# A scan's matmuls with high weights merged over both parts of its state, with a VectorE reduction and a later tanh

## The chip, the cores and the metric

The kernel runs on one core of a Trainium2 chip. The metric is the device time of one execution in microseconds (us), here the median of several runs. The core has five engines that run their own instruction streams and meet only at semaphores: TensorE (PE, with its weight loads PEld), VectorE (DVE), ScalarE (ACT), GpSimd (POOL) and SyncE (SP, which here only issues DMAs).

## The reference, cut to what matters

Input x is 8 sequences of 512 time steps with 256 features. Four layers follow, each added to its input: a gating of x (which in this kernel reduces to a scale), a mixture of experts for each token (one shared gated unit in two halves and eight experts with two chosen by a router), an LSTM over time, and a second scan over time. The last two are what matters here:

```
# LSTM cell, for each of 512 steps
A = xw_t + prev_h @ Wh
i, f, o = sigmoid(A[:, 0:256]), sigmoid(A[:, 256:512]), sigmoid(A[:, 512:768])
g = tanh(A[:, 768:1024])
next_c = f * prev_c + i * g
next_h = o * tanh(next_c)
...
# last scan, for each of 512 steps
gate = sigmoid(h @ Wh.T + z_t @ Wz.T + b)
h_new = tanh(h * leak + gate * z_t)
```

z_t is the sum of the LSTM's output and its input, so the last scan can follow the LSTM at some distance.

## The kernel before

The feature dimension lies on the 128 partitions in KD = 2 tiles, the batch of B = 8 in the columns. Everything is one loop over `s`, the LSTM's time step, in every engine's stream (`for s in range(BEGIN, END + 1)`); the work of one step is written out by hand in the order in which each engine is to do it. The last scan runs LAG = 11 steps behind the LSTM (`scan = s - LAG`), so the steps 11 to 511 hold both, and 11 steps at the end hold the scan alone. Matrix work that isn't recurrent is cut into pieces and put behind the recurrent matmuls of each step by the table PIECES (`fill(s)`): a chunk of 16 steps has its expert matmuls (`up`, `down`), the LSTM's input products (`gate_tile`) and the scan's (`scan_inputs`, for PART = 8 steps at a time). So the pattern repeats every 16 steps.

Precision: float32 values are held as two float16 parts, high and low, and a product is high weights times high part, low weights times high part, and high weights times low part. The LSTM's state lies in `h_both`, with both parts side by side, so that its high weights meet both in one matmul of 16 columns (`high_weights`, two groups of sums, one per part) and its low weights the high part in one of 8 columns (`low_weights`). A VectorE reduction (`summed`, L685) adds the two groups. The scan's state lies in `s_hi` and `s_lo`; its three products all add into one group `scan_ps`, 12 matmuls of 8 columns per step.

One step of each engine, as far as it is touched:

- TensorE: low weights of f, i and g; high weights of f (`f_done`), then of i and g (`ig_done`); the scan's 8 matmuls on `s_hi` and, behind a wait for `s_lo_ready`, 4 on `s_lo` (`s_done`); o's 8 matmuls (`o_done`); the fill.
- VectorE: `early` work (a moe sum, a split); reductions of f and of i and g; `late` work; `parts` (L702); reduction of o; the cell's sum (L708); `route_step` (the router's small instructions, in some steps); the scan's `gated` (L713) and `s_pre` (L718); `h_both`'s high part (L727), `h` (L729), its low part (L733).
- ScalarE: tanh of i, g and f (L461); the scan's tanh `s_gate` (L465), straight from PSUM; tanh of o (L470); tanh of the cell (L473); the scan's new state as `s_hi` (L477) and `s_hist` (L478).
- GpSimd: `s_lo` (L408) and `leaked` (L410), and some larger work.

Of the kernel before, what the change touches and what calls it, by code (L numbers as in the profile page):

```python
# [7 lines left out]
ALU = mybir.AluOpType  # L8
# [3 lines left out]
B, T, D = 8, 512, 256  # L12
# [85 lines left out]
def wait(eng, sem, count):  # L98
    if count > 0:
        eng.wait_ge(sem, count)  # L100


def build(nc, x, cond, vec_cols, L0_W1, L0_W2, router_W, router_b, w1, w3, w2, W1e, W2e,
          Wx, Wh, bias_rows, L3_W, out):
    with ExitStack() as ctx:
        def sb(name, shape, dt=F32):
            return ctx.enter_context(nc.sbuf_tensor(name, shape, dt))

        def pb(name, shape):
# [94 lines left out]
        gated = sb("gated", [P, KD, B])  # L204
        leaked = sb("leaked", [P, KD, B])
        s_pre = sb("s_pre", [P, KD, B])
        s_hi = sb("s_hi", [P, 2, KD, B], F16)
        s_lo = sb("s_lo", [P, 2, KD, B], F16)
        s_hist = sb("s_hist", [P, 2, KD, PART, B])
        y = sb("y", [P, 2, KD, PART, B])  # L210

# [3 lines left out]
        fo_ps = [pb(f"fo_ps{r}", [P, 2, 4, PTOK]) for r in range(2)]  # L215
        up_ps = [pb(f"up_ps{r}", [P, 4, TOK]) for r in range(2)]
        tok_ps = pb("tok_ps", [P, 512])
        scan_ps = pb("scan_ps", [P, KD, PTOK])

        w_cond, w_gate, w_vecs, w_bias = sem("w_cond"), sem("w_gate"), sem("w_vecs"), sem("w_bias")  # L220
        w_router = sem("w_router")
# [25 lines left out]
        parts_done, cell_done, tanh_done = sem("parts_done"), sem("cell_done"), sem("tanh_done")  # L247
        hi_ready, h2_ready, lo_ready = sem("hi_ready"), sem("h2_ready"), sem("lo_ready")
        z_ready, z_split, scan_in_done = sem("z_ready"), sem("z_split"), sem("scan_in_done")
        s_done, s_sig, s_gated, s_pre_done = sem("s_done"), sem("s_sig"), sem("s_gated"), sem("s_pre_done")  # L250
        s_hi_ready, s_lo_ready, leaked_ready = sem("s_hi_ready"), sem("s_lo_ready"), sem("leaked_ready")
        s_hist_ready = sem("s_hist_ready")
        y_ready = sem("y_ready")
# [79 lines left out]
        def _(pool):  # L333
# [12 lines left out]
            pool.wait_ge(s_hi_ready, 1)  # L346
            pool.tensor_tensor(h_both[:, 0, :, 1, :], cond2[:, :, :], h_both[:, 0, :, 0, :], ALU.subtract)\
                .then_inc(lo_ready, 1)
            pool.tensor_tensor(s_lo[:, 0], condT[:, :, :], s_hi[:, 0], ALU.subtract).then_inc(s_lo_ready, 1)
            pool.tensor_tensor(leaked[:, :, :], condT[:, :, :], leak[:, :, :], ALU.mult).then_inc(leaked_ready, 1)  # L350

            def split_biases():
# [21 lines left out]
            for s in range(BEGIN, END + 1):  # L374
                if s == base(0):
                    split_biases()
                scan = s - LAG
                for c, v in live(s):
                    if v == X1_SPLIT_AT:
                        pool.wait_ge(x1_high, c + 1)  # L380
                        pool.tensor_tensor(x1_p[1][:, c % 2], x1T[:, c % 3], x1_p[0][:, c % 2], ALU.subtract)\
                            .then_inc(x1_low, 1)
                    if v == X2_AT:
                        pool.wait_ge(x2_high, c + 1)
                        pool.tensor_tensor(x2_p[1][:, :, :], x2T[:, c % 2], x2_p[0][:, :, :], ALU.subtract)\
                            .then_inc(x2_low, 1)
                p = part_at(s, Z_AFTER)
                if p is not None:
                    pool.wait_ge(z_ready, p + 1)
                    pool.tensor_tensor(z_p[1][:, :, :], z[:, p % 2].rearrange("p k t b -> p k (t b)"),  # L390
                                       z_p[0][:, :, :], ALU.subtract).then_inc(z_split, 1)
                p = part_at(s, Y_AFTER)
                if p is not None:
                    wait(pool, y_stored[p % 2], 16 * (p // 2))
                    pool.wait_ge(s_hist_ready, PART * (p + 1))
                    pool.tensor_tensor(y[:, p % 2].rearrange("p k t b -> p (k t b)"),
                                       z[:, p % 2].rearrange("p k t b -> p (k t b)"),
                                       s_hist[:, p % 2].rearrange("p k t b -> p (k t b)"), ALU.add)\
                        .then_inc(y_ready, 1)
                for c, v in live(s):  # L400
                    if v == POW_AT:
                        pool.wait_ge(logits_ready, c + 1)
                        pool.tensor_tensor(exp_neg[:, :], euler[:, :], neg_logits[:, :], ALU.pow)\
                            .then_inc(exp_ready, 1)
                if 0 <= scan < T - 1:
                    was = s_hist[:, scan // PART % 2, :, scan % PART, :]
                    pool.wait_ge(s_hist_ready, scan + 1)
                    pool.tensor_tensor(s_lo[:, (scan + 1) % 2], was, s_hi[:, (scan + 1) % 2], ALU.subtract)\  # L408
                        .then_inc(s_lo_ready, 1)
                    pool.tensor_tensor(leaked[:, :, :], was, leak[:, :, :], ALU.mult).then_inc(leaked_ready, 1)  # L410

        @block.scalar
        def _(act):
# [20 lines left out]
            for s in range(BEGIN, END + 1):  # L434
# [22 lines left out]
                if 0 <= s < T:  # L457
# [2 lines left out]
                    act.wait_ge(f_summed, s + 1)  # L460
                    act.activation(now[:, 0:3 * HB], gate_sums[:, s % 2, 0:3 * HB], ACT.Tanh, scale=0.5 / SCALE)\  # L461
                       .then_inc(igf_act, 1)
                if 0 <= scan < T:
                    act.wait_ge(s_done, scan + 1)
                    act.activation(s_gate[:, :, :],  # L465
                                   scan_ps[:, :, scan % PART * B:(scan % PART + 1) * B], ACT.Tanh,
                                   scale=0.5 / SCALE).then_inc(s_sig, 1)
                if 0 <= s < T:
                    act.wait_ge(o_summed, s + 1)
                    act.activation(now[:, 4 * HB:5 * HB], gate_sums[:, s % 2, 3 * HB:4 * HB], ACT.Tanh,  # L470
                                   scale=0.5 / SCALE).then_inc(o_act, 1)
                    act.wait_ge(cell_done, s + 1)
                    act.activation(tanh_c[:, :], then[:, 3 * HB:4 * HB], ACT.Tanh, scale=0.5).then_inc(tanh_done, 1)  # L473
                if 0 <= scan < T:
                    act.wait_ge(s_pre_done, scan + 1)
                    if scan < T - 1:
                        act.activation(s_hi[:, (scan + 1) % 2], s_pre[:, :, :], ACT.Tanh).then_inc(s_hi_ready, 1)  # L477
                    act.activation(s_hist[:, scan // PART % 2, :, scan % PART, :], s_pre[:, :, :], ACT.Tanh)\  # L478
                       .then_inc(s_hist_ready, 1)

        @block.vector
        def _(dve):
# [14 lines left out]
            dve.wait_ge(w_cond, 16)  # L497
            link(dve.tensor_scalar(cond2[:, :, :], condT[:, :, :], 2.0, None, ALU.mult))
            dve.tensor_copy(h_both[:, 0, :, 0, :], cond2[:, :, :]).then_inc(hi_ready, 1)
            dve.tensor_copy(s_hi[:, 0], condT[:, :, :]).then_inc(s_hi_ready, 1)  # L500
# [187 lines left out]
            for s in range(BEGIN, END + 1):  # L688
# [10 lines left out]
                if 0 <= s < T:  # L699
                    pairs = now[:, 0:4 * HB].rearrange("p (a x) -> p a x", a=2)  # L700
                    dve.wait_ge(igf_act, s + 1)
                    dve.scalar_tensor_tensor(out=parts[:, :, :], in0=pairs[:, :, 0:HB], scalar=1.0,  # L702
                                             in1=pairs[:, :, HB:2 * HB], op0=ALU.add, op1=ALU.mult)\
                       .then_inc(parts_done, 1)
                    dve.wait_ge(o_done, s + 1)
                    summed(slice(3 * HB, 4 * HB), fo_ps[half], slice(2, 4), s).then_inc(o_summed, 1)
                    dve.wait_ge(parts_done, s + 1)
                    dve.scalar_tensor_tensor(out=then[:, 3 * HB:4 * HB], in0=parts[:, 1], scalar=0.5,  # L708
                                             in1=parts[:, 0], op0=ALU.mult, op1=ALU.add).then_inc(cell_done, 1)
# [27 lines left out]
        def _(pe):  # L737
# [44 lines left out]
            def scan_inputs(p):  # L782
                if p == 0:
                    pe.wait_ge(w_low, len(SPLITS))
                pe.wait_ge(z_split, p + 1)
                wait(pe, s_sig, PART * p)
                for o in range(KD):
                    add(scan_ps[:, o, :], bias_parts[:, :], pick_tok[:, 4 * KD + o], start=(o == 0))
                    for k in range(KD):
                        ins = add_split(scan_ps[:, o, :], [w[:, KD + k, P * o:P * (o + 1)] for w in leak_p],  # L790
                                        [a[:, k] for a in z_p])
                ins.then_inc(scan_in_done, 1)

# [76 lines left out]
            for s in range(BEGIN, END + 1):  # L870
# [27 lines left out]
                if 0 <= scan < T:  # L898
                    s_at = scan % PART * B
                    pe.wait_ge(s_hi_ready, scan + 1)  # L900
                    for o in range(KD):
                        for k in range(KD):
                            for w in leak_p:
                                add(scan_ps[:, o, s_at:s_at + B], w[:, k, P * o:P * (o + 1)], s_hi[:, scan % 2, k, :])
                    pe.wait_ge(s_lo_ready, scan + 1)
                    for o in range(KD):
                        for k in range(KD):
                            ins = add(scan_ps[:, o, s_at:s_at + B], leak_p[0][:, k, P * o:P * (o + 1)],
                                      s_lo[:, scan % 2, k, :])
# [56 lines left out]
```

## Time and profile before

| | us |
|---|---|
| median of 3 runs | 1368.64 (1364.4 to 1370.61) |
| profiled execution | 1364.12 |
| its span, first to last instruction | 1362.2 |
| TensorE busy | 1266.1 (93%) |
| VectorE busy | 1166.8 (86%) |
| ScalarE busy | 696.2 (51%) |
| GpSimd busy | 365.0 (27%) |
| mean granted TensorE clock | 0.968 |

A busy share says how long an engine had an instruction under way, not that the kernel waited for it. Small instructions overlap in the records of one engine: the next one starts before the one ahead has ended. So the distance between two starts (the pitch) is what an instruction takes from the engine, and its duration is what those wait who need its result.

### The profile page before, as it was taken

The numbers are of one execution on the slowest core, as the hardware profiler recorded it, in microseconds if no ns is written. First come the engines' busy times: TensorE is split into PE (matmuls) and PEld (weight loads), VectorE is DVE, ScalarE is ACT, GpSimd is POOL, SyncE is SP. The second block draws the span as 40 slices with busy tenths as digits, with TensorE's granted clock in tenths as the row PEclk, the third lists the DMA queues.
The fourth block names the chain that finished last, engine by engine and source line by source line (L and its number), as shares of the span: only waits on it lengthen the run. The fifth ranks groups of instructions, "written<-read, shape, count | busy, mean of one in ns | idle before, by whom it ended". The sixth has DMA issues, their size and how long they took to land.

```text
span 1362.2 us, 82383 instructions
## 1 busy us (share of the span) xinstructions
PE 1266.1 (93%) x33812; PEld 1167.0 (86%) x33812; DVE 1166.8 (86%) x6800; ACT 696.2 (51%) x3748; POOL 365.0 (27%) x1269
## 2 busy tenths in 40 slices
PE   4799999999999999999999999999999999999974
PEld 3689888888888889988888898889889888889873
DVE  5888888888888888888888888888888888888863
ACT  3545555555555555555555555555555555555543
POOL 3112222222322222222222232222223222222222
PEclk8999999999999999999999999999999999999955
DMA  8000000000000000000000000000000000000000
GB/s 281 6 8 12 12 6 12 12 10 12 12 10 8 12 10 12 12 12 6 11 12 10 12 12 10 8 12 12 10 12 12 9 9 12 6 7 8 7 5 8
DMA packets 34633, 22.67 MB, mean 17 GB/s; under 512 B 19280, under 2 KB 33232, under 8 KB 34256
## 3 DMA queue, kind: packets, MB, share of 16 engines
q1 hardware_dynamic: 33024, 17.31, 4.4%
q8 instruction: 265, 4.34, 1.3%
q14 instruction: 112, 0.92, 0.2%
q10 hardware_dynamic: 1232, 0.10, 0.1%
HBM read 13.20 MB, written 4.19 MB: 13 GB/s over the span
## 4 chain that ended last, share of the span: by engine, by line
DVE 49%; PE 40%; issue 7%; ACT 2%; SPq 1%; DMA 1%; DVEq 0%; POOLq 0%
PE fo_ps L758 11%; DVE gate_sums L685 11%; PE ig_ps L758 10%; PE tok_ps L758 8%; DVE hid_lo L670 7%; DVE moe_sum L591 6%; PE scan_ps L758 6%; PE up_ps L758 5%; DVE h_both L727 4%; DVE parts L702 4%; DVE gated L713 3%; DVE s_pre L718 2%; DVE hid L606 2%; DVE h L729 1%; SPq L299 1%
## 5 line engine op out<-in xcount | busy, mean ns | idle before, releaser
L408 POOL TENSOR_TENSOR s_lo<-s_hist,s_hi 128x16 f16<-128x16 f32 x511 | 114.7, 225 | 891.5 <-ACT s_hist L478 891.5
L758 PE MATMUL fo_ps<-h_both,Wh_lo 128*128 128x8 f16 x4096 | 254.9, 168 | 53.5 <-DVE h_both L727 42.8
L758 PEld LDWEIGHTS fo_ps<-h_both,Wh_lo 128*128 128x128 f16 x4096 | 175.6, 96 | 123.3 <-DVE h_both L727 109.1
L461 ACT ACTIVATE cell_gates<-gate_sums 128x48 f32<-128x48 f32 x512 | 124.4, 243 | 294.6 <-DVE gate_sums L685 290.8
L758 PE MATMUL fo_ps<-h_both,Wh_hi 128*128 128x16 f16 x4096 | 250.6, 169 | 0.7 <-DVE h_both L733 0.4
L685 DVE TENSOR_REDUCE gate_sums<-fo_ps 128x16 f32<-128x32 f32 x1024 | 191.0, 187 | 69.7 <-PE fo_ps L758 63.9
L470 ACT ACTIVATE cell_gates<-gate_sums 128x16 f32<-128x16 f32 x512 | 110.5, 216 | 198.3 <-DVE gate_sums L685 198.3
L758 PE MATMUL up_ps<-x_hi,W1e_hi 128*128 128x128 f16 x1024 | 191.1, 220 | 3.6 <-DVE hid L606 3.6
L758 PE MATMUL up_ps<-x_lo,W1e_hi 128*128 128x128 f16 x1024 | 191.0, 220 | 0.0
L758 PE MATMUL up_ps<-x_hi,W1e_lo 128*128 128x128 f16 x1024 | 191.0, 220 | 0.0
L758 PE MATMUL ig_ps<-h_both,Wh_hi 128*128 128x16 f16 x4096 | 176.5, 169 | 0.0
L758 PEld LDWEIGHTS fo_ps<-h_both,Wh_hi 128*128 128x128 f16 x4096 | 175.1, 96 | 1.2 <-DVE h_both L733 1.0
L758 PE MATMUL ig_ps<-h_both,Wh_lo 128*128 128x8 f16 x4096 | 175.0, 166 | 0.0
L758 PE MATMUL scan_ps<-s_hi,leakW_hi 128*128 128x8 f16 x2048 | 162.7, 166 | 9.5 <-ACT s_hi L477 9.5
L477 ACT ACTIVATE s_hi<-s_pre 128x16 f16<-128x16 f32 x511 | 110.3, 216 | 109.1 <-DVE s_pre L718 88.9
L758 PE MATMUL scan_ps<-s_hi,leakW_lo 128*128 128x8 f16 x2048 | 162.3, 166 | 0.0
L758 PE MATMUL tok_ps<-W2e_hi,hid_hi 128*128 128x256 f16 x512 | 139.5, 272 | 5.4 <-issue 4.5
L670 DVE TENSOR_TENSOR hid_lo<-hid,hid_hi 128x256 f16<-128x256 f32 x320 | 139.3, 443 | 3.5 <-ACT hid L452 1.3
L758 PE MATMUL tok_ps<-W2e_lo,hid_hi 128*128 128x256 f16 x512 | 139.7, 273 | 0.0
L758 PE MATMUL tok_ps<-W2e_hi,hid_lo 128*128 128x256 f16 x512 | 139.6, 273 | 0.0
L758 PEld LDWEIGHTS ig_ps<-h_both,Wh_lo 128*128 128x128 f16 x4096 | 139.1, 96 | 0.0
L758 PEld LDWEIGHTS ig_ps<-h_both,Wh_hi 128*128 128x128 f16 x4096 | 139.0, 96 | 0.0
(163 smaller groups left out, 4589.7 us busy)
## 6 DMA issues: line engine op xcount, KB each, us to landing
x_in<-x_dram SPq DMA_DIRECT2D x32, 128.0 KB, 2.5
out_dram<-y SPq DMA_DIRECT2D x64, 64.0 KB, 2.0
W1e_sb<-W1e_dram SPq DMA_DIRECT2D x4, 512.0 KB, 8.9
W2e_sb<-W2e_dram SPq DMA_DIRECT2D x4, 512.0 KB, 9.0
w_sb<-w_dram SPq DMA_DIRECT2D x3, 512.0 KB, 7.1
Wx_sb<-Wx_dram SPq DMA_DIRECT2D x1, 1024.0 KB, 8.9
Wh_sb<-Wh_dram SPq DMA_DIRECT2D x1, 1024.0 KB, 10.8
gateW<-L_W_dram SPq DMA_DIRECT2D x2, 256.0 KB, 3.2
```

The costliest lines, as they stand in the source:

```text
L408: pool.tensor_tensor(s_lo[:, (scan + 1) % 2], was, s_hi[:, (scan + 1) % 2], ALU.subtract)\
L461: act.activation(now[:, 0:3 * HB], gate_sums[:, s % 2, 0:3 * HB], ACT.Tanh, scale=0.5 / SCALE)\
L470: act.activation(now[:, 4 * HB:5 * HB], gate_sums[:, s % 2, 3 * HB:4 * HB], ACT.Tanh, scale=0.5 / SCALE).then_inc(o_act, 1)
L477: act.activation(s_hi[:, (scan + 1) % 2], s_pre[:, :, :], ACT.Tanh).then_inc(s_hi_ready, 1)
L591: ins = dve.scalar_tensor_tensor(out=moe_sum[:, :], in0=got, scalar=combine[:, c % 2, q - SHARED:q - SHARED + 1], in1=moe_sum[:, :], op0=A ...
L606: return dve.scalar_tensor_tensor(out=to[:, (UNITS * c + q) % 3], in0=glu_tmp[:, q, :], scalar=0.5 / SCALE ** 2, in1=up_ps[q][:, 2:4, :].r ...
L670: dve.tensor_tensor(hid_p[1][:, r], hid[:, r], hid_p[0][:, r], ALU.subtract)\
L685: return dve.tensor_reduce(gate_sums[:, s % 2, to].rearrange("p (j b) -> p j b", b=B), ps[:, :, tiles, at:at + B].rearrange("p a j b -> p ...
L702: dve.scalar_tensor_tensor(out=parts[:, :, :], in0=pairs[:, :, 0:HB], scalar=1.0, in1=pairs[:, :, HB:2 * HB], op0=ALU.add, op1=ALU.mult)\
L713: dve.scalar_tensor_tensor(out=gated[:, :, :], in0=s_gate[:, :, :], scalar=1.0, in1=z[:, scan // PART % 2, :, scan % PART, :], op0=ALU.add ...
L727: dve.scalar_tensor_tensor(out=h_both[:, (s + 1) % 2, :, 0, :], in0=o, scalar=1.0, in1=tc, op0=ALU.add, op1=ALU.mult).then_inc(hi_ready, 1)
L758: return mm(to, w, a, start=start, stop=True, skip_group_check=True)
```

## The change

The scan's state gets the layout of the LSTM's: `s_both` holds both parts side by side. Its low weights meet the high part in 4 matmuls of 8 columns, its high weights both parts in 4 matmuls of 16 columns, which write two groups of sums. VectorE adds the groups into `s_sums` by a reduction placed behind o's. ScalarE's tanh of the scan reads `s_sums`, and stands behind o's tanh instead of ahead of it. The wait of the next `scan_inputs` moves from the tanh to the reduction.

```
-        s_hi = sb("s_hi", [P, 2, KD, B], F16)
-        s_lo = sb("s_lo", [P, 2, KD, B], F16)
+        s_both = sb("s_both", [P, 2, KD, 2, B], F16)
+        s_sums = sb("s_sums", [P, KD, B])
...
-        scan_ps = pb("scan_ps", [P, KD, PTOK])
+        scan_ps = pb("scan_ps", [P, 2, KD, PTOK])
...  (ScalarE)
-                if 0 <= scan < T:
-                    act.wait_ge(s_done, scan + 1)
-                    act.activation(s_gate[:, :, :],
-                                   scan_ps[:, :, scan % PART * B:(scan % PART + 1) * B], ACT.Tanh,
-                                   scale=0.5 / SCALE).then_inc(s_sig, 1)
                 if 0 <= s < T:
                     act.wait_ge(o_summed, s + 1)
                     act.activation(now[:, 4 * HB:5 * HB], gate_sums[:, s % 2, 3 * HB:4 * HB], ACT.Tanh,
                                    scale=0.5 / SCALE).then_inc(o_act, 1)
+                if 0 <= scan < T:
+                    act.wait_ge(s_summed, scan + 1)
+                    act.activation(s_gate[:, :, :], s_sums[:, :, :], ACT.Tanh, scale=0.5 / SCALE).then_inc(s_sig, 1)
+                if 0 <= s < T:
                     act.wait_ge(cell_done, s + 1)
                     act.activation(tanh_c[:, :], then[:, 3 * HB:4 * HB], ACT.Tanh, scale=0.5).then_inc(tanh_done, 1)
...  (VectorE)
                     summed(slice(3 * HB, 4 * HB), fo_ps[half], slice(2, 4), s).then_inc(o_summed, 1)
+                if 0 <= scan < T:
+                    s_at = scan % PART * B
+                    dve.wait_ge(s_done, scan + 1)
+                    dve.tensor_reduce(s_sums[:, :, :],
+                                      scan_ps[:, :, :, s_at:s_at + B].rearrange("p a o b -> p o b a"), AX.X, ALU.add)\
+                       .then_inc(s_summed, 1)
+                if 0 <= s < T:
                     dve.wait_ge(parts_done, s + 1)
...  (TensorE)
-                wait(pe, s_sig, PART * p)
+                wait(pe, s_summed, PART * p)
...
                     for o in range(KD):
                         for k in range(KD):
-                            for w in leak_p:
-                                add(scan_ps[:, o, s_at:s_at + B], w[:, k, P * o:P * (o + 1)], s_hi[:, scan % 2, k, :])
+                            add(scan_ps[:, 0, o, s_at:s_at + B], leak_p[1][:, k, P * o:P * (o + 1)],
+                                s_both[:, scan % 2, k, 0, :])
                     pe.wait_ge(s_lo_ready, scan + 1)
                     for o in range(KD):
                         for k in range(KD):
-                            ins = add(scan_ps[:, o, s_at:s_at + B], leak_p[0][:, k, P * o:P * (o + 1)],
-                                      s_lo[:, scan % 2, k, :])
+                            ins = add(scan_ps[:, :, o, s_at:s_at + B], leak_p[0][:, k, P * o:P * (o + 1)],
+                                      s_both[:, scan % 2, k])
```

GpSimd's `s_lo` (L408) and ScalarE's `s_hi` (L477) write into `s_both` instead, otherwise unchanged.

## Rows read from the trace of the kernel before

**Rows 1.** The page: busy us, share of the span and instructions of each engine.
```profile
PE 1266.1 (93%) x33812; PEld 1167.0 (86%) x33812; DVE 1166.8 (86%) x6800; ACT 696.2 (51%) x3748; POOL 365.0 (27%) x1269
```
**Rows 2.** Waits, 200 to 1200 us: us in total, times, longest.
```profile
PEld fo_ps L758 <- DVE h_both L727: 77.1, 221, 0.7
DVE gate_sums L685 <- PE fo_ps L758: 46.0, 124, 1.1
PE fo_ps L758 <- DVE h_both L727: 24.1, 74, 0.5
```
**Rows 3.** The page: shares of the chain that ended last, by engine.
```profile
DVE 49%; PE 40%; issue 7%; ACT 2%; SPq 1%; DMA 1%; DVEq 0%; POOLq 0%
```
**Rows 4.** VectorE's timeline, one plain step: start us, us, engine, line, operation.
```profile
608.97 0.18 DVE L685 TENSOR_REDUCE gate_sums<-fo_ps 128x16 f32<-128x32 f32 x1
609.08 0.17 DVE L708 SCALAR_TENSOR_TENSOR cell_gates<-parts 128x16 f32<-128x16 f32 x1
609.17 0.17 DVE L713 SCALAR_TENSOR_TENSOR gated<-s_gate,z 128x16 f32<-128x16 f32 x1
609.38 0.17 DVE L718 SCALAR_TENSOR_TENSOR s_pre<-gated,leaked 128x16 f32<-128x16 f32 x1
609.61 0.18 DVE L727 SCALAR_TENSOR_TENSOR h_both<-cell_gates,tanh_c 128x16 f16<-128x16 f32 x1
...
610.44 0.19 DVE L685 TENSOR_REDUCE gate_sums<-fo_ps 128x16 f32<-128x32 f32 x1
```
**Rows 5.** ScalarE's timeline in the same step.
```profile
608.66 0.17 ACT L465 ACTIVATE s_gate<-scan_ps 128x16 f32<-128x16 f32 x1
609.18 0.21 ACT L470 ACTIVATE cell_gates<-gate_sums 128x16 f32<-128x16 f32 x1 [0.35 <-DVE gate_sums L685]
609.30 0.20 ACT L473 ACTIVATE tanh_c<-cell_gates 128x16 f32<-128x16 f32 x1
```
**Rows 6.** TensorE's timeline: the scan's first matmul, then o's.
```profile
600.63 0.17 PE L758 MATMUL scan_ps<-s_hi,leakW_hi 128*128 128x8 f16 x1
...
600.93 0.24 PE L758 MATMUL fo_ps<-h_both,Wh_lo 128*128 128x8 f16 x4
601.03 0.24 PE L758 MATMUL fo_ps<-h_both,Wh_hi 128*128 128x16 f16 x4
```
**Rows 7.** VectorE's timeline, a step with TensorE late.
```profile
624.91 0.18 DVE L727 SCALAR_TENSOR_TENSOR h_both<-cell_gates,tanh_c 128x16 f16<-128x16 f32 x1
...
625.90 0.19 DVE L685 TENSOR_REDUCE gate_sums<-fo_ps 128x16 f32<-128x32 f32 x1
```
**Rows 8.** Timeline of the end, the scan alone: its tanh, then `gated`.
```profile
1345.36 0.18 ACT L465 ACTIVATE s_gate<-scan_ps 128x16 f32<-128x16 f32 x1 [0.66 <-PE scan_ps L758]
1345.57 0.18 DVE L713 SCALAR_TENSOR_TENSOR gated<-s_gate,z 128x16 f32<-128x16 f32 x1 [1.23 <-ACT s_gate L465]
```
**Rows 9.** VectorE's timeline, from o's reduction to `h_both` in two routing steps.
```profile
603.76 0.18 DVE L685 TENSOR_REDUCE gate_sums<-fo_ps 128x16 f32<-128x32 f32 x1
...
604.17 0.17 DVE L713 SCALAR_TENSOR_TENSOR gated<-s_gate,z 128x16 f32<-128x16 f32 x1
...
604.47 0.17 DVE L727 SCALAR_TENSOR_TENSOR h_both<-cell_gates,tanh_c 128x16 f16<-128x16 f32 x1
...
636.57 0.18 DVE L685 TENSOR_REDUCE gate_sums<-fo_ps 128x16 f32<-128x32 f32 x1
...
637.19 0.17 DVE L713 SCALAR_TENSOR_TENSOR gated<-s_gate,z 128x16 f32<-128x16 f32 x1
...
637.48 0.17 DVE L727 SCALAR_TENSOR_TENSOR h_both<-cell_gates,tanh_c 128x16 f16<-128x16 f32 x1
```
**Rows 10.** Windows (busy PE, PEld, DVE, ACT, POOL; PEclk; DMA); then VectorE's timeline.
```profile
528.00:531.50 3.50, 3.45 (x109) 3.23 (x105) 3.26 (x18) 1.58 (x9) 1.20 (x5) 1.00 0.10 23
531.50:535.00 3.50, 3.50 (x67) 3.50 (x64) 2.28 (x13) 1.87 (x10) 1.06 (x3) 0.51 0.02 5
...
534.89 0.19 DVE L685 TENSOR_REDUCE gate_sums<-fo_ps 128x16 f32<-128x32 f32 x1 [1.12 <-PE fo_ps L758]
```

More of the change, by code:

```diff
@@ L249, in build @@
         z_ready, z_split, scan_in_done = sem("z_ready"), sem("z_split"), sem("scan_in_done")
-        s_done, s_sig, s_gated, s_pre_done = sem("s_done"), sem("s_sig"), sem("s_gated"), sem("s_pre_done")
+        s_done, s_summed, s_sig = sem("s_done"), sem("s_summed"), sem("s_sig")
+        s_gated, s_pre_done = sem("s_gated"), sem("s_pre_done")
         s_hi_ready, s_lo_ready, leaked_ready = sem("s_hi_ready"), sem("s_lo_ready"), sem("leaked_ready")
@@ L348, in _ @@
                 .then_inc(lo_ready, 1)
-            pool.tensor_tensor(s_lo[:, 0], condT[:, :, :], s_hi[:, 0], ALU.subtract).then_inc(s_lo_ready, 1)
+            pool.tensor_tensor(s_both[:, 0, :, 1, :], condT[:, :, :], s_both[:, 0, :, 0, :], ALU.subtract).then_inc(s_lo_ready, 1)
             pool.tensor_tensor(leaked[:, :, :], condT[:, :, :], leak[:, :, :], ALU.mult).then_inc(leaked_ready, 1)
@@ L407, in _ @@
                     pool.wait_ge(s_hist_ready, scan + 1)
-                    pool.tensor_tensor(s_lo[:, (scan + 1) % 2], was, s_hi[:, (scan + 1) % 2], ALU.subtract)\
+                    pool.tensor_tensor(s_both[:, (scan + 1) % 2, :, 1, :], was, s_both[:, (scan + 1) % 2, :, 0, :], ALU.subtract)\
                         .then_inc(s_lo_ready, 1)
@@ L476, in _ @@
                     if scan < T - 1:
-                        act.activation(s_hi[:, (scan + 1) % 2], s_pre[:, :, :], ACT.Tanh).then_inc(s_hi_ready, 1)
+                        act.activation(s_both[:, (scan + 1) % 2, :, 0, :], s_pre[:, :, :], ACT.Tanh).then_inc(s_hi_ready, 1)
                     act.activation(s_hist[:, scan // PART % 2, :, scan % PART, :], s_pre[:, :, :], ACT.Tanh)\
@@ L499, in _ @@
             dve.tensor_copy(h_both[:, 0, :, 0, :], cond2[:, :, :]).then_inc(hi_ready, 1)
-            dve.tensor_copy(s_hi[:, 0], condT[:, :, :]).then_inc(s_hi_ready, 1)
+            dve.tensor_copy(s_both[:, 0, :, 0, :], condT[:, :, :]).then_inc(s_hi_ready, 1)
             for k in range(KD):
@@ L785, in scan_inputs @@
                 pe.wait_ge(z_split, p + 1)
-                wait(pe, s_sig, PART * p)
+                wait(pe, s_summed, PART * p)
                 for o in range(KD):
-                    add(scan_ps[:, o, :], bias_parts[:, :], pick_tok[:, 4 * KD + o], start=(o == 0))
+                    add(scan_ps[:, 0, o, :], bias_parts[:, :], pick_tok[:, 4 * KD + o], start=(o == 0))
                     for k in range(KD):
-                        ins = add_split(scan_ps[:, o, :], [w[:, KD + k, P * o:P * (o + 1)] for w in leak_p],
+                        ins = add_split(scan_ps[:, 0, o, :], [w[:, KD + k, P * o:P * (o + 1)] for w in leak_p],
                                         [a[:, k] for a in z_p])
```

## The prediction, made before the change was run

> **What bounds the kernel now.** I read from coarse to fine. First the page's busy times [rows 1]: TensorE 93%, VectorE 86%. Two engines look full, so a change that takes matmuls from one and gives a reduction to the other can't be judged from this view. Second the waits of the steady stretch from 200 to 1200 us, which holds 398 time steps, 2.51 us each [rows 2]. TensorE waits for VectorE's `h_both` (L727) in 221 + 74 = 295 of the 398 steps, 101 us in all, 0.34 us each time, or 0.25 per step. A TensorE that ran late would not wait for the recurrence in three steps of four. VectorE waits for `fo_ps` in 124 steps for 46.0 us, 0.37 us each; that is mostly no lateness either, but the time in which the cell's own matmuls follow the new h. Third the chain that ended last [rows 3]: it gives PE 40% and DVE 49%. The reader should not take this as "TensorE bounds 40%": where TensorE's instructions stand back to back the chain may run through them, although the step would not end sooner without them.
>
> Fourth, one plain step of VectorE [rows 4] with ScalarE's instructions of the same step [rows 5]. It is a loop of latencies. I count from the start of o's reduction, 608.97: the cell's sum starts at 0.11, `gated` at 0.20, `s_pre` at 0.41, `h_both` at 0.64. The next step's reduction of f starts 0.83 behind `h_both`, at 610.44. On ScalarE o's tanh starts at 0.21, the cell's at 0.33, ending at 0.53, and `h_both` starts 0.11 after that end. So in a plain step `h_both` waits for the cell's tanh, and the scan's two VectorE instructions stand in a gap that this wait leaves open: they cost nothing. The scan's tanh (L465) starts at 608.66, 0.52 before o's, in ScalarE's idle time. This gap, from 0.20 to 0.64, is where the change acts.
>
> **The change part by part.**
>
> *TensorE.* Each step loses 4 of the scan's 12 matmuls; the 4 of the last group take 16 columns and write two groups of sums. In the trace the 12 take 600.63 to 600.93, 0.025 us each with 8 columns; four of the cell's take 0.24 busy with 8 columns and with 16 alike [rows 6]. So TensorE gains 4 x 0.025 = 0.10 us per step. This gain lies behind the i and g matmuls and ahead of o's; o's reduction starts at the pitch behind `parts` in nearly all steps, so it doesn't wait for o's matmuls. The gain is on the path only where TensorE comes late to the next step's first matmul. Two of sixteen steps show that: in one it takes 0.99 from `h_both` to f's reduction, not 0.83 [rows 7], in the other 0.88. Together 0.21 us per sixteen steps is all that a faster TensorE gives back.
>
> *VectorE.* It gets one reduction in o's form, 16 outputs from 32 inputs in PSUM. It waits for the scan's matmuls, which stand ahead of o's on TensorE, so they are done. It stands between o's reduction and the cell's sum: start 0.11, end 0.11 + 0.18 = 0.29; the cell's sum goes from 0.11 to 0.23. That puts 0.12 on everything behind it.
>
> *ScalarE.* The scan's tanh leaves idle time and stands behind o's, which starts at 0.21 as before. It can start at the later of 0.21 + 0.12 (the pitch from 609.18 to 609.30) and 0.29 + 0.04 (VectorE's end to ScalarE's start, as from 608.97 + 0.18 to 609.18): 0.33 or 0.34. It now reads SBUF; from PSUM it took 0.17, while the cell's tanh from SBUF behind another takes 0.20 [rows 5]. I take 0.20: it ends at 0.54. The cell's tanh, queued behind it, starts at 0.46 and ends at 0.66 (its input is there at 0.23 + 0.17 = 0.40).
>
> *What is late next.* `gated` waits for the scan's tanh at the head of VectorE's queue; `s_pre` and `h_both` stand behind it, and TensorE waits for `h_both`. From ScalarE's end to `gated` takes 0.04 (1345.36 + 0.18 to 1345.57 [rows 8]), so `gated` starts at 0.58. Where `h_both` needn't wait for its own tanh, it comes 0.29 to 0.30 behind `gated` (637.19 to 637.48, 604.17 to 604.47 [rows 9]). Its own tanh allows 0.66 + 0.11 = 0.77, so it starts at 0.58 + 0.30 = 0.88 instead of 0.64: +0.24 us. What lay in the gap is now a serial chain of reduction, tanh, `gated`, `s_pre`, `h_both`.
>
> In steps with routing work between the cell's sum and `gated`, part of this is hidden again [rows 9]. I went through the sixteen steps from 601.45 on. In ten, `h_both` comes at 0.64 or 0.65: +0.24 each. In one it comes at 0.71 (603.76 to 604.47) with `gated` at 0.41; moved by 0.12 that is 0.53, still under 0.58, so +0.17. In five it comes at 0.78 to 0.91, as from 636.57 to 637.48 with `gated` at 0.62: there the tanh is ready in time, and the reduction's 0.12 alone counts. Sum for sixteen steps: 10 x 0.24 + 0.17 + 5 x 0.12 = 3.17 us; less TensorE's 0.21: 2.96.
>
> The scan runs in the steps 11 to 522, so the first 11 don't change. Steps 11 to 479: 469 / 16 x 2.96 = 86.8 us. The last 32 with the cell have no routing: 32 x 0.24 = 7.7. The 11 steps of the scan alone at the end are serial through all engines [rows 8]; each gets the reduction and its handover, 0.18 + 0.04, and 0.03 for the tanh from SBUF, while the dropped matmuls lay in the wait for GpSimd: 11 x 0.25 = 2.8. Together 97.3.
>
> *GpSimd and other waits.* In plain steps `s_lo` and `leaked` come some 0.1 us later against `h_both`, as they already do in routing steps, where no wait for them shows. The group with high weights meets both parts behind `s_lo`, 4 matmuls as before. The next scan inputs wait for the reduction instead of the tanh. I cost these at 0, covered by the 0.25 us that TensorE idles per step; without that cover o's matmuls, o's reduction and `h_both` would be late by what `s_lo` is late. No DMA moves.
>
> *The clock.* The granted clock is 1.00 in the steady stretch but for two falls to half, the 1.2 GHz level, one in the window from 531.5 to 535 [rows 10]. TensorE had been busy 3.45 of the 3.5 us before. The step that it hit had VectorE idle for 1.12 us ahead of f's reduction instead of 0.36: 0.76 lost. The trace doesn't tell what brings a fall; a longer step leaves TensorE idle more, so I allow for more of them in the 31 groups of sixteen steps. Bounds: the two gone (-1.5) or one in all 31 (29 more at 0.76, +22). I take six more at 0.5, as each step has more slack: 3 us. The Trainium skill (TensorE: Matmul & The Clock Gate, Why this matters for your kernels) ties drops in mid-kernel to gaps between bursts of matmuls that are longer than any here; by that rule none is added and the sum would be 3 us less. The trace speaks against it: two drops, and no wait over 0.7 us in [rows 2].
>
> Sum: 97.3 + 3 = +100 us on the profiled execution's 1364.1 us (span 1362.2), so 1464. That execution is 4.5 us under the median of the runs, 1368.64; the median becomes 1469.
>
> Bounds of the unknown terms. If the new reduction starts 0.09 behind o's (the pitch from the cell's sum to `gated`) and the tanh takes 0.17, `gated` starts at 0.54: 0.04 less in eleven of sixteen steps, -14 us. If the tanh hands over as late as the cell's does, 0.11 after its end, it starts at 0.65: 0.07 more in eleven, +24 us. With the clock's terms the forecast's own range is 1450 to 1505.
> The Trainium skill (ScalarE: Activation LUTs, Rules for kernel authors) budgets about 0.3 us per ACTIVATE plus 0.83 ns per element, an estimate of 0.31 for 16 elements; then `gated` would start 0.11 later and the sum be some 38 us more. The rows have 0.20 and decide.
>
> **The rivals.**
> *Only the reduction's place counts.* If the scan's tanh were ready by the time `gated` needs it, every one of the 501 steps with both parts would pay 0.12 and no more: 60, less TensorE's 6 (0.21 for each of some 30 groups), plus the end's 2.8: +57, 1425 us. `gated` would have to start by 0.77 - 0.30 = 0.47, so the chain to it would have to be 0.11 shorter than I read. For it: I add up four handovers, each read elsewhere. Against it: no row shows a shorter one. 8%.
> *TensorE is the bound, and the kernel gets faster.* Place: the end of each step's fill; price: -0.10 x 501 = -50 us, 1319. For it: 93% busy, 40% of the chain. Against: 295 waits in 398 steps. It decides only where TensorE is late by more than the 0.24 that VectorE's path gets; the largest lateness I find is 0.16, in one step of sixteen. 3%.
> *The clock stays down for long.* In 3.5 us it had 67 matmuls against 109 before [rows 10], 1.6 times the time each; TensorE's work of 2.51 - 0.25 = 2.26 us per step would take 3.6 and set the pace: about 1900 us. For it: two falls already. Against: both ended within a few us. 3%.
> *No change,* if the path didn't run through these instructions: 1369, 1%.
>
> **How the numbers follow.** The forecast has 85%, and the predicted time is its own, 1469. The range is its own, widened on the low side toward the 1425 case: 1440 to 1505. About 0.5% (7 us) is what a measurement of this kernel can tell from no change. Faster by more: 3%. Within: 2%. Slower: 95%.
>
> **What the profile after would show.** Right: VectorE idle ahead of `gated` in ten or eleven of sixteen steps, waiting for `s_gate`; from o's reduction to `h_both` 0.88 in plain steps and 0.12 more than before in the five; the scan's tanh at 0.20; eight scan matmuls in 0.20 us; TensorE waiting for `h_both` some 0.55 us per step (0.25 + 0.2 + 0.1), its busy share near 85%; 0.83 from `h_both` to f's reduction in the two late steps too. Wrong: a `gated` that doesn't wait, steps that don't grow although it does, long stretches at clock 0.50, or o's reduction waiting for TensorE.

## The result, and the profile after

The changed kernel takes 1462.11 us, the median of 4 runs (1457.71 to 1464.52); the kernel before takes 1366.52 us in the same comparison (1364.29 to 1370.61). The ratio is 1.0692, with a 95% interval of 1.0652 to 1.0732: 6.9% slower, +95.6 us. The forecast was 1469 us, +100.

The page of the profile after, engines and then the chain by engine, against [rows 1, 3]:

```profile
PE 1281.3 (88%) x31764; PEld 1144.0 (78%) x31764; DVE 1211.4 (83%) x7312; ACT 710.1 (49%) x3748; POOL 367.7 (25%) x1269
...
DVE 62%; PE 18%; ACT 10%; issue 9%; SPq 1%; DMA 1%; DVEq 0%; POOL 0%; POOLq 0%
```

2048 matmuls are gone and 512 VectorE instructions have come, as the change says. Every engine's share of the span fell: the steps became longer. ScalarE's share of the chain rose from 2% to 10%, and TensorE's fell from 40% to 18%, although TensorE's busy time hardly changed. The 40% had not been 40% of need.

VectorE's timeline of a plain step after, to be laid beside [rows 4]:

```profile
654.57 0.18 DVE L686 TENSOR_REDUCE gate_sums<-fo_ps 128x16 f32<-128x32 f32 x1
654.67 0.18 DVE L711 TENSOR_REDUCE s_sums<-scan_ps 128x16 f32<-128x32 f32 x1
654.77 0.17 DVE L716 SCALAR_TENSOR_TENSOR cell_gates<-parts 128x16 f32<-128x16 f32 x1
655.14 0.18 DVE L721 SCALAR_TENSOR_TENSOR gated<-s_gate,z 128x16 f32<-128x16 f32 x1 [0.21 <-ACT s_gate L471]
655.35 0.17 DVE L726 SCALAR_TENSOR_TENSOR s_pre<-gated,leaked 128x16 f32<-128x16 f32 x1
655.45 0.17 DVE L735 SCALAR_TENSOR_TENSOR h_both<-cell_gates,tanh_c 128x16 f16<-128x16 f32 x1
...
656.27 0.19 DVE L686 TENSOR_REDUCE gate_sums<-fo_ps 128x16 f32<-128x32 f32 x1
```

And ScalarE's in the same step, beside [rows 5]:

```profile
654.79 0.22 ACT L467 ACTIVATE cell_gates<-gate_sums 128x16 f32<-128x16 f32 x1 [0.36 <-DVE gate_sums L686]
654.91 0.20 ACT L471 ACTIVATE s_gate<-s_sums 128x16 f32<-128x16 f32 x1
655.02 0.20 ACT L474 ACTIVATE tanh_c<-cell_gates 128x16 f32<-128x16 f32 x1
```

From o's reduction on, `gated` now starts at 0.57 (0.20 before), `s_pre` at 0.78 (0.41) and `h_both` at 0.88 (0.64). The forecast had 0.58, 0.78 and 0.88. VectorE stands idle ahead of `gated` and names ScalarE's `s_gate`. The cell's tanh, which used to end last, ends at 0.65 and waits unused for 0.23 us. From `h_both` to f's reduction it is 0.82, against 0.83 before.

Steps with routing work behave differently. In the one laid beside the second pair of [rows 9], `gated` stands behind the routing and finds the tanh ready (no wait is given for it), and `h_both` comes at 0.98 instead of 0.91:

```profile
676.04 0.19 DVE L686 TENSOR_REDUCE gate_sums<-fo_ps 128x16 f32<-128x32 f32 x1
...
676.73 0.17 DVE L721 SCALAR_TENSOR_TENSOR gated<-s_gate,z 128x16 f32<-128x16 f32 x1
...
677.02 0.17 DVE L735 SCALAR_TENSOR_TENSOR h_both<-cell_gates,tanh_c 128x16 f16<-128x16 f32 x1
```

The waits from 200 to 1200 us, 371 steps, against [rows 2]:

```profile
PEld fo_ps L766 <- DVE h_both L735: 153.7, 344, 0.9
PE fo_ps L766 <- DVE h_both L735: 71.7, 211, 0.8
DVE gate_sums L686 <- PE fo_ps L766: 45.6, 119, 1.2
DVE gated L721 <- ACT s_gate L471: 33.5, 161, 0.2
```

TensorE's weight loads wait 0.41 us per step for the recurrence (0.19 before), its matmuls 0.19 (0.06 before). The first two rows also show a mistake in how I read [rows 2]: 344 + 211 is more than 371 steps. The two are the weight load and the matmul behind one and the same wait in many steps, so neither their counts nor their times may be added. In the kernel before, the matmuls stand idle for 32.3 us in this window, and for 31.3 us of that the weight loads stand idle too.

The view leaves out waits under 0.15 us. The 161 of its last row are seven positions of the sixteen, in which `gated` waits 0.21; in three more it waits 0.08 to 0.13. That makes the ten or eleven positions of the forecast.

TensorE's timeline of the scan after, beside [rows 6]: 8 matmuls from 653.74, the four of 16 columns as long busy as the four of 8. The eight of 16 columns ahead of them start 0.025 apart (653.54 to 653.74).

```profile
653.54 0.34 PE L766 MATMUL ig_ps<-h_both,Wh_hi 128*128 128x16 f16 x8
653.74 0.24 PE L766 MATMUL scan_ps<-s_both,leakW_lo 128*128 128x8 f16 x4
653.84 0.24 PE L766 MATMUL scan_ps<-s_both,leakW_hi 128*128 128x16 f16 x4
```

### The profile page after: what moved, and what is told of

Its sections match the earlier page's. It is cut to its first block, busy times and chain, and to the rows that moved or that the text cites. A ratio compares the mean times of both kernels' runs of the same rounds, so it can differ in the third digit from the quotient of the medians.

```text
span 1459.5 us, 78799 instructions
## 1 busy us (share of the span) xinstructions
PE 1281.3 (88%) x31764; PEld 1144.0 (78%) x31764; DVE 1211.4 (83%) x7312; ACT 710.1 (49%) x3748; POOL 367.7 (25%) x1269
## 4 chain that ended last, share of the span: by engine, by line
DVE 62%; PE 18%; ACT 10%; issue 9%; SPq 1%; DMA 1%; DVEq 0%; POOL 0%; POOLq 0%
DVE gate_sums L686 15%; PE fo_ps L766 7%; DVE hid_lo L671 7%; DVE moe_sum L592 7%; DVE gated L721 6%; DVE h_both L735 6%; DVE parts L703 5%; ACT cell_gates L467 5%; PE ig_ps L766 5%; PE up_ps L766 3%; ACT s_gate L471 3%; PE scan_ps L766 2%; DVE h L737 2%; ACT cell_gates L463 1%; DVE hid L607 1%
## 5 line engine op out<-in xcount | busy, mean ns | idle before, releaser
L766 PE MATMUL fo_ps<-h_both,Wh_lo 128*128 128x8 f16 x4096 | 262.4, 170 | 129.7 <-DVE h_both L735 109.9
L410 POOL TENSOR_TENSOR s_both<-s_hist,s_both 128x16 f16<-128x16 f32 x511 | 117.7, 230 | 994.7 <-ACT s_hist L479 994.7
L766 PEld LDWEIGHTS fo_ps<-h_both,Wh_lo 128*128 128x128 f16 x4096 | 172.3, 97 | 228.8 <-DVE h_both L735 219.9
L478 ACT ACTIVATE s_both<-s_pre 128x16 f16<-128x16 f32 x511 | 110.6, 216 | 186.5 <-DVE s_pre L726 186.5
L721 DVE SCALAR_TENSOR_TENSOR gated<-s_gate,z 128x16 f32<-128x16 f32 x512 | 88.0, 172 | 63.0 <-ACT s_gate L471 53.0
L766 PE MATMUL scan_ps<-s_both,leakW_lo 128*128 128x8 f16 x2048 | 124.5, 167 | 12.3 <-ACT s_both L478 12.3
```

Of the source, the lines that this page charges most:

```text
L410: pool.tensor_tensor(s_both[:, (scan + 1) % 2, :, 1, :], was, s_both[:, (scan + 1) % 2, :, 0, :], ALU.subtract)\
L478: act.activation(s_both[:, (scan + 1) % 2, :, 0, :], s_pre[:, :, :], ACT.Tanh).then_inc(s_hi_ready, 1)
L721: dve.scalar_tensor_tensor(out=gated[:, :, :], in0=s_gate[:, :, :], scalar=1.0, in1=z[:, scan // PART % 2, :, scan % PART, :], op0=ALU.add ...
L766: return mm(to, w, a, start=start, stop=True, skip_group_check=True)
```

## The experiments

Theory S: each step's recurrence passes through VectorE's queue, and the change made `gated`, which stands ahead of `h_both` in it, wait for a tanh that it had found ready. Rival R: the extra VectorE instruction per step is the cost. Rival T: TensorE's work sets the time, so that what changes it, or its clock, decides. All ratios are to the kernel before, with runs of it on the same chip.

### The tanh alone, late

```
 (ScalarE, kernel before)
-                if 0 <= scan < T:   # the scan's tanh, from scan_ps
...
                 o's tanh
+                if 0 <= scan < T:   # the same tanh, behind o's
```

> The kernel before with one edit: the scan's tanh stands behind o's, still reading PSUM; no reduction, 12 matmuls as before. Theory S (what costs is that gated waits for the late tanh, and h_both stands behind gated): the tanh starts 0.33 behind o's reduction, takes 0.17, gated starts at 0.54 and h_both at 0.84 instead of 0.64 in ten of sixteen steps, +0.13 in one, nothing in the five long routing steps: 2.1 us per sixteen steps, some +60 us, ratio 1.044. Rival R (VectorE's extra reduction per step is the cost): no change, ratio 1.00. Rival T (TensorE's work decides): no change.

Measured: 1435.74 us, ratio 1.0507 (1.0489 to 1.0524), +69 us without a reduction and with all 12 matmuls. The plain step of VectorE:

```profile
643.09 0.18 DVE L686 TENSOR_REDUCE gate_sums<-fo_ps 128x16 f32<-128x32 f32 x1
643.21 0.17 DVE L709 SCALAR_TENSOR_TENSOR cell_gates<-parts 128x16 f32<-128x16 f32 x1
643.63 0.17 DVE L714 SCALAR_TENSOR_TENSOR gated<-s_gate,z 128x16 f32<-128x16 f32 x1 [0.25 <-ACT s_gate L469]
...
643.93 0.17 DVE L728 SCALAR_TENSOR_TENSOR h_both<-cell_gates,tanh_c 128x16 f16<-128x16 f32 x1
```

`gated` at 0.54 and `h_both` at 0.84, both as theory S had them. It is the larger part of the loss by itself, and both rivals said that nothing would move.

### The reduction alone

```
 (VectorE, kernel before, behind o's reduction)
+                    dve.tensor_reduce(spare[:, :, :], <o's two groups in fo_ps>, AX.X, ALU.add)
```

> The kernel before with one more reduction of o's form behind o's on VectorE, whose result nobody reads; matmuls and tanhs as before. Theory S with the sizes read from the changed kernel (pitch behind a reduction 0.10, the cell's sum at 0.20): h_both +0.08 in every step of both kinds, 1.3 us per sixteen steps less 0.15 for TensorE's lateness, +37 us, ratio 1.027. Rival R (the whole loss is VectorE's extra instruction): 1.069.

Measured: 1397.54 us, 1.0231 (1.0214 to 1.0248), +31 us.

```profile
642.30 0.18 DVE L686 TENSOR_REDUCE gate_sums<-fo_ps 128x16 f32<-128x32 f32 x1
642.40 0.18 DVE L708 TENSOR_REDUCE spare<-fo_ps 128x16 f32<-128x32 f32 x1
642.50 0.17 DVE L711 SCALAR_TENSOR_TENSOR cell_gates<-parts 128x16 f32<-128x16 f32 x1
...
643.02 0.18 DVE L730 SCALAR_TENSOR_TENSOR h_both<-cell_gates,tanh_c 128x16 f16<-128x16 f32 x1
```

The cell's sum comes at 0.20 instead of 0.11 or 0.12, and `h_both` at 0.72 instead of 0.64: +0.08. The two parts alone make +69 and +31 us, together +100; the whole change makes +96. In a plain step they overlap (0.20 and 0.08 alone, 0.24 together); in four of the five long routing steps the late tanh costs 0.01 or nothing, in the fifth 0.06. So rival R accounts for a third of the loss at most, not for all of it.

### Both early

```
 (VectorE, changed kernel)
                 late(s)
+                <the scan's reduction>
...
                 <o's reduction>
-                <the scan's reduction>
 (ScalarE)
+                <the scan's tanh from s_sums>
                 <o's tanh>
-                <the scan's tanh from s_sums>
```

> The changed kernel with the reduction put ahead of parts and the tanh back ahead of o's: merged matmuls, the same 8 scan matmuls, the same reduction, but gated doesn't wait. Theory S: h_both back at 0.64 behind o's reduction, and only the reduction's pitch of 0.10 us is paid, in the 14 of 16 steps in which VectorE has late work ahead of parts: 1.4 us per sixteen steps less some 0.2 for TensorE, +37 us, ratio 1.027. Rival R: as the changed kernel, 1.069. Rival T (TensorE's saving is worth its 0.10 per step): at or under 1.00.

Measured: 1389.83 us, 1.0174 (1.0157 to 1.0191). The same matmuls, the same reduction and the same tanh as in the changed kernel cost 1.7% instead of 6.9% in another order. The reduction is cheaper than I expected:

```profile
651.25 0.41 DVE L670 TENSOR_TENSOR hid_lo<-hid,hid_hi 128x256 f16<-128x256 f32 x1
651.58 0.18 DVE L702 TENSOR_REDUCE s_sums<-scan_ps 128x16 f32<-128x32 f32 x1
651.68 0.18 DVE L708 SCALAR_TENSOR_TENSOR parts<-cell_gates 128x32 f32<-128x32 f32 x1
```

From `hid_lo` to `parts` it is 0.43 with the reduction between them. In the changed kernel, where none stands there, it is 0.40:

```profile
624.55 0.41 DVE L671 TENSOR_TENSOR hid_lo<-hid,hid_hi 128x256 f16<-128x256 f32 x1
624.95 0.19 DVE L703 SCALAR_TENSOR_TENSOR parts<-cell_gates 128x32 f32<-128x32 f32 x1
```

The large instruction leaves 0.07 unused ahead of `parts`, and the reduction's 0.10 costs only the rest. It is about so in most positions; in three the whole 0.10 is paid. Sixteen steps together take 0.58 us more than before.

### h first

VectorE's order in the changed kernel becomes `h_both`, `h`, `gated`, the low part of h, `s_pre`.

```
+                    <h_both, h>
                     <gated>
-                    <s_pre, h_both, h>
                     <low part of h_both>
+                    <s_pre>
```

> The changed kernel with VectorE's order turned: h_both and h ahead of gated, the low part of h, then s_pre. Theory S: h_both no longer waits for the scan's tanh but for the cell's, at 0.76 behind o's reduction; that alone would give +23 us, 1.017. But s_pre comes at 1.14 instead of 0.78, so s_lo comes about 1.2 us behind h_both and TensorE's scan matmuls with high weights, and o's behind them, wait for it: up to 0.1 us per step more, so between 1.017 and 1.055. Rival R: 1.069, since every instruction is still there.

Measured: 1495.95 us, 1.0944 (1.0925 to 1.0962), outside what I had given and the slowest of all. The start of `h_both` did come forward to 0.75, as expected (653.00 is 0.10 behind o's reduction, so `h_both` at 653.64 is at 0.74). ScalarE, VectorE and the waits (360 steps) of this kernel:

```profile
652.04 0.38 ACT L454 ACTIVATE hid<-up_ps 128x256 f32<-128x256 f32 x1
...
652.45 0.42 DVE L671 TENSOR_TENSOR hid_lo<-hid,hid_hi 128x256 f16<-128x256 f32 x1 [0.23 <-ACT hid L454]
652.79 0.18 DVE L703 SCALAR_TENSOR_TENSOR parts<-cell_gates 128x32 f32<-128x32 f32 x1
...
653.00 0.18 DVE L711 TENSOR_REDUCE s_sums<-scan_ps 128x16 f32<-128x32 f32 x1
...
653.64 0.18 DVE L726 SCALAR_TENSOR_TENSOR h_both<-cell_gates,tanh_c 128x16 f16<-128x16 f32 x1 [0.30 <-ACT tanh_c L474]
```

```profile
PEld scan_ps L768 <- POOL s_both L410: 80.6, 338, 0.4
...
DVE hid_lo L671 <- ACT hid L454: 32.4, 135, 0.6
```

Two things stand behind `s_pre`. GpSimd's low part comes late, and TensorE waits for it with the scan's matmuls, o's behind them: that one I had named. The other I had missed: on ScalarE the large `hid` activations stand behind the scan's two tanhs, so they end later, `hid_lo` waits for them, and `parts`, behind `hid_lo`, with it. `parts` comes 1.83 us or more behind `h_both` in seven positions of sixteen in which it had come after 1.56. The fall of the clock was at its most frequent too (mean 0.937 against 0.968): 23 falls between step 11 and step 480, against 8 in the changed kernel. The steps under them are 14 us longer than others of their positions, against 7 us there, so the clock is some 7 of the 34 us by which this order is slower than the changed kernel.

### TensorE: four matmuls fewer, four more

```
 (kernel before; fewer)
-                            for w in leak_p:
-                                add(..., w[...], s_hi[...])
+                            add(..., leak_p[1][...], s_hi[...])
 (more)
+                            for w in leak_p + (leak_p[1],):
```

> The kernel before with the scan's four matmuls of high weights on the high part left out (the output lacks that product): 8 scan matmuls of 8 columns, as many matmuls as the changed kernel, nothing else changed. Theory S (TensorE is off the path but for two late steps of sixteen): 0.21 us per sixteen steps, -6 us, ratio 0.995. Rival T (TensorE's work is on the path, 0.10 us in each of 501 steps): -50 us, 0.963.

> The kernel before with the scan's four matmuls of low weights done twice (the output has that product twice): 16 scan matmuls. Theory S: TensorE idles 0.25 us per step on average, but only 0 to 0.06 in six of the sixteen steps; there the 0.10 comes through: about 0.5 us per sixteen steps, +16 us, ratio 1.011. Rival T: +50 us, 1.037.

Measured: fewer 1365.49 us, 0.9994 (0.9978 to 1.001), no difference; more 1377.13 us, 1.0098 (1.0074 to 1.0123). So what the change saves on TensorE is worth nothing by itself, while an equal load more would cost 1%: TensorE stands just off the path. Rival T is excluded for the saving. (The clock moves a little against both: between step 11 and step 480 the profile with four fewer has four falls, the kernel before two, the one with four more none. These are single executions, and executions of one kernel differ in it.) The theory's own 0.995 lies below the interval too. Of the two late steps that I had counted, the one with 0.99 from `h_both` to f's reduction has 0.99 still with four fewer. In the kernel before, the timelines of VectorE and TensorE in that step show why:

```profile
623.77 0.41 DVE L586 COPY moe_sum<-tok_ps 128x256 f32<-128x256 f32 x1
...
624.13 0.19 PE L758 MATMUL ig_ps<-x_lo,Wx_hi 128*128 128x64 f16 x1
624.33 0.27 PE L758 MATMUL tok_ps<-W2e_hi,hid_hi 128*128 128x256 f16 x1
```

The pitch of these 64-column matmuls is 0.03, but the next comes 0.20 later: it starts 0.15 behind the end of VectorE's instruction that reads the previous sum out of `tok_ps` (623.77 to 624.18). So that lateness hangs on VectorE, not on how much TensorE has to do.

### The clock

```
 (TensorE, changed kernel, behind fill(s))
+                if 0 <= scan < T and s < T and s % STEPS:
+                    pe.wait_ge(s_summed, scan + 1)
+                    for n in range(3):
+                        add(<an unread third group of scan_ps>, leak_p[0][:, n, 0:P], leak_p[1][:, n, 0:P])
```

> The changed kernel with three matmuls of 128 columns that nobody reads behind TensorE's other work, in fifteen of sixteen steps, where TensorE waits anyway. In the changed kernel's profile the clock fell 9 times in the steady stretch for 3.4 or 6.8 us, against 2 in the kernel before. Theory: these falls cost 0.4 to 0.9 us each; with more work on TensorE fewer come, none to two, and 4 to 7 us are given back: ratio to before 1.064 to 1.066 against 1.069. Rival: the falls cost nothing beyond the waits; ratio unchanged, or worse by the filler's own 0.17 us where it makes TensorE late.

Measured: 1453.92 us (1453.03 to 1456.13), 1.0656 (1.0636 to 1.0675). More work on TensorE makes the changed kernel 8 us faster by the medians; the intervals of the two ratios overlap a little, so the size is uncertain, but no execution of either kernel lies among those of the other, in time or in mean clock (0.967 to 0.973 with the filler, 0.950 to 0.960 without). The profile agrees: span 1451.1 against 1459.5, mean clock 0.970 against 0.954, and the same plain step of 2.54 us. Between step 11 and step 480 it has no fall of the clock against eight; the nine of the expectation count one at 69.6 us in, ahead of step 11. That stretch takes 1255.7 us against 1263.4, 7.7 less, and in the changed kernel the steps under the eight falls are 7.0 us longer than others of their positions. Two windows of the changed kernel, ahead of such a fall and in it; the clock is the third value from the end:

```profile
769.20:772.70 3.50, 3.18 (x81) 2.64 (x82) 3.20 (x19) 1.67 (x10) 1.37 (x5) 1.00 0.01 2
772.60:776.00 3.40, 3.40 (x61) 3.40 (x58) 2.34 (x16) 1.18 (x7) 0.40 (x2) 0.51 0.16 43
```

### Looking for a faster version: gated first, and one wait less

```
 (VectorE, kernel before; gated first)
-                route_step(s)
                 <gated>
+                route_step(s)
                 <s_pre>
 (one wait; the third variant swaps the two lines instead)
-                    dve.wait_ge(o_act, s + 1)
                     dve.wait_ge(tanh_done, s + 1)
```

> The kernel before with gated ahead of the router's small instructions instead of behind them. It looks for a version faster than both. In the steps with routing h_both comes at 0.78 to 0.91 behind o's reduction since routing, gated and s_pre follow one another, and s_pre waits 0.20 for gated. With gated first, that 0.20 is spent on routing: 0.07 to 0.12 us less in seven steps of sixteen, 0.6 us per sixteen steps, -17 us, ratio 0.987. Rival (VectorE's count of instructions decides): no change.

> The kernel before without h_both's wait for o's tanh: the wait for the cell's tanh, which stands behind o's on ScalarE, covers it. It asks why h_both starts 0.11 behind the end of the cell's tanh while gated starts 0.04 behind the scan's. Theory W (the second of two waits costs it): h_both comes at 0.57 instead of 0.64 in plain steps, 0.07 in eleven of sixteen, less what TensorE's lateness takes back: about 0.6 us per sixteen steps, -19 us, ratio 0.986. Rival P (a tanh that follows another closely hands over later): no change.

> The kernel before with h_both's two waits in the other order, for the cell's tanh first and for o's tanh second; nothing left out. Theory W with the detail that only a late second wait costs: h_both at 0.57, ratio 0.986, as without the second wait. If any second wait costs, wherever it stands, or none does: 1.00.

> The kernel before with gated ahead of the router's instructions, which measured 0.988, and without h_both's wait for o's tanh. If both gains add up: 0.975. If TensorE, which then has under 0.1 us to spare in half of the steps, becomes late: between 0.980 and 0.988.

Measured: gated first 1349.47 us, 0.988 (0.9861 to 0.9899). One wait 1348.84 us, 0.9862 (0.9846 to 0.9877). Waits swapped 1351.36 us, 0.9887 (0.9871 to 0.9903). Gated first with one wait 1330.18 us, 0.9727 (0.9714 to 0.974), 2.7% faster than the kernel before and 9% faster than the changed one. With one wait VectorE and ScalarE do this in a plain step (two views):

```profile
619.99 0.18 DVE L685 TENSOR_REDUCE gate_sums<-fo_ps 128x16 f32<-128x32 f32 x1
...
620.57 0.18 DVE L726 SCALAR_TENSOR_TENSOR h_both<-cell_gates,tanh_c 128x16 f16<-128x16 f32 x1
```

```profile
620.34 0.20 ACT L473 ACTIVATE tanh_c<-cell_gates 128x16 f32<-128x16 f32 x1
```

`h_both` starts 0.03 behind the tanh's end (620.54 to 620.57) and at 0.58, where it had started 0.11 behind it and at 0.64. Swapping the waits does the same (`h_both` at 0.57 or 0.58), so it isn't the number of waits but that the second one is the late one.

### The merge on the faster version

The same merged matmuls, early reduction and early tanh, on the version with 0.9727.

> The version that measured 0.9727 (gated first, h_both with one wait) with the merged matmuls, the reduction ahead of parts and the tanh ahead of o's. It asks whether the merge pays once TensorE is tight: in that version TensorE comes late in six of sixteen steps, 0.63 us together. Theory S: the reduction costs what it cost on the kernel before, about 24 us; four matmuls fewer give back at most 0.4 us of the 0.63 per sixteen steps, 12 us: ratio 0.98 to 0.985, still behind 0.9727. Rival T (TensorE now bounds): under 0.97.

Measured: 1352.28 us, 0.9905 (0.9888 to 0.9923). Against 0.9727 the merge costs 1.8%, as it cost 1.7% on the kernel before. It was somewhat worse than expected, although here TensorE's four matmuls do give something back. By the medians of the sixteen positions, the way from `h_both` to f's reduction becomes 0.38 us shorter per sixteen steps, about what I had allowed for. But the reduction ahead of `parts` makes the way from f's reduction to o's 0.69 longer, and `gated`, which now stands ahead of the routing, waits for the tanh (0.26 behind o's reduction in most steps instead of 0.21) and brings `h_both` 0.28 later per sixteen steps.

## Why the prediction was right, and where it was not

**The bound.** Right: a loop of latencies through VectorE's queue, with TensorE off the path; four fewer matmuls measure 0.9994. The evidence that I gave for it was read wrongly: "295 of 398 steps" and "0.25 per step" each add two rows on the same waits. What holds is 221 of 398 steps and 0.19 us per step for the weight loads, of which the matmuls share 0.06. So the cover of 0.25 us that I counted on for a late `s_lo` was smaller than I said, and the 0.55 that I forecast for after is the same wrong sum (0.61 by it). TensorE's work of 2.26 us per step in the rival on the clock is a little too small for the same reason.

**gated waits, and h_both behind it.** Right in place and in size: 0.57 and 0.88 against the forecast 0.58 and 0.88, in eleven positions of sixteen. The tanh alone made +69 us.

**The reduction's place.** The mechanism was right, the size not: I let it push the cell's sum from 0.11 to 0.23, it went to 0.20. The cell's sum follows the new reduction after 0.10. So the five long routing steps came 0.07 to 0.10 later, not 0.12. Over the sixteen positions, from o's reduction to `h_both`, it made 2.87 us where I had 3.17.

**What TensorE gives back.** I subtracted 0.21 us per sixteen steps as TensorE's gain. The two steps did lose it (f's reduction is 0.82 behind `h_both` in both positions; over all sixteen it is 0.30), but hardly through the four matmuls: with the tanh alone late and all 12 matmuls kept it is 0.30 as well, so the longer step took it up. By itself the saving gives the 0.05 of the smaller late step.

**The sum over the steady stretch.** From `h_both` of step 11 to that of step 480 the timelines have 1178.2 us before and 1263.4 after, +85.1, where I had 86.8 and 3 for the clock. This agreement is partly luck, as several terms were off in opposite directions. Taking for each of the sixteen positions the median from `h_both` to `h_both` over 320 steps, a group of sixteen takes 40.0 us before and 42.6 after: 2.6 and not 2.96, which is 76 us over 29.3 groups. Of the other 9 us, 5.5 lie in the steps under the six additional falls of the clock. The rest lies in single steps that are up to 0.34 us longer than others of their positions at full clock; I had no term for them, and their cause isn't shown.

**The clock.** "Six more falls" is the count between step 11 and step 480, two before and eight after. That was luck, as no row gave the number. The price was too low: 3 us forecast, 5.5 measured. Three of the eight falls hit the step that was hit before and cost 0.41 to 0.48, less than the 0.76 of [rows 10], as the argument from slack had it; others hit a step in which they cost 0.9, and two lasted 6.8 us instead of 3.4. The filler experiment gave back 7.7 us in that stretch by removing all eight. The Trainium skill (TensorE: Matmul & The Clock Gate, Why this matters for your kernels) ties drops in mid-kernel to idle gaps between bursts of matmuls. By that rule none would have been added, and the trace disagrees: the clock fell eight times in a stretch in which no wait of TensorE's was longer than 0.9 us. The filler shows that more work on TensorE keeps the falls away; what brings one stays open.

**The ends.** Steps 480 to 510 took 78.4 us against 71.8, +6.6 for 30 steps, 0.22 each where I had 0.24. The start up to step 11 took 2.3 us more, which I had at 0; this is most likely chance and no work of the change, as the kernel with four matmuls fewer, which is the kernel before up to step 11, took 3.4 us more there (92.2 against 88.8). From `h_both` of step 510 to the end it was 26.7 against 23.3, +3.4 (forecast 2.8 for the 11 scan steps; one of them went from 1.61 to 1.88, 0.27). All together 2.3 + 85.1 + 6.6 + 3.4 = 97.4, up to rounding the difference of the spans (1459.5 - 1362.2).

**ScalarE's price.** 0.20 from SBUF, as taken; 200 ns in the mean over 371 in the profile after. The budget of some 0.3 us in the Trainium skill (ScalarE: Activation LUTs, Rules for kernel authors) is stated there for an ACTIVATE whose bias is a pointer operand. The scan's tanh is given no bias, so my estimate from it, with `gated` at 0.69, applied it where it doesn't belong; the trace has 0.57.

**GpSimd's low part at no cost.** Right for this change, whose waits name none for it. The low part ends 0.73 us behind `h_both`, where it had been 0.59 in plain steps and 0.73 in routing ones. With h first it ends at 1.21, and TensorE waits for it.

## What to carry to other kernels

In an in-order queue the price of a late operand is paid by everything behind the instruction that takes it: before moving a producer, look at what stands behind its consumer. Ask of each saved instruction whether its engine is late at that place; here four matmuls fewer were worth nothing, four more cost 1%, and the best gains (2.7%) came from what VectorE's queue does while it waits. When a change makes steps longer, look at what the matmul clock does.

## What the runs showed of the hardware that I had not expected

- `h_both`, a VectorE instruction with two waits of which the later-listed one is satisfied last, starts 0.11 us after its producer's end; with the one wait alone, or with the two in the other order, 0.03. In this kernel that is worth 1.1 to 1.4%.
- ScalarE's tanh of 16 columns takes 0.17 us from PSUM and 0.20 to 0.22 from SBUF, and the next tanh may start 0.07 behind the one from PSUM (643.43 and 643.50 with the tanh late) but 0.11 to 0.12 behind one from SBUF.
- A matmul of 16 columns costs TensorE the same 0.025 us as one of 8, and small VectorE instructions follow one another after 0.08 to 0.12 us although each is recorded with 0.17 to 0.19; where one reads the other's result, as `s_pre` does `gated`'s, it is 0.20 to 0.21.
- The clock fell to its lower level behind stretches in which TensorE was mostly busy by the profile: 3.45 of 3.5 us ahead of both falls of the kernel before, 2.52 to 3.21 of 3.5 us ahead of the eight after. Three unread matmuls of 128 columns per step removed all eight and made the kernel 8 us faster by the medians.
